# Loading the flipped diagonal tiles of rows 8 to 15 of a graph kernel, with new engine orders

**Profile.** The page is one execution under the profiler, slowest core; times in us unless marked ns, Lnnn a source line. Parts: engine busy times, 40 slices in busy tenths (PEclk is TensorE's granted clock), DMA queues, the critical chain, the costliest instruction groups (busy, mean ns, idle before and its releaser), DMA issues.

```text
span 173.7 us, 3509 instructions; the slowest of 8 cores (171.8 to 173.7 us)
## 1 busy us (share of the span) xinstructions
PE 153.0 (88%) x1008; PEld 69.4 (40%) x1008; DVE 105.4 (61%) x367; ACT 67.4 (39%) x227; POOL 16.1 (9%) x25
## 2 busy tenths in 40 slices
PE   0383989789999999998999999999999999999940
PEld 0351535344545553353333333333333335346620
DVE  2887999689899987175620174473046268504754
ACT  3377799968988658612200121010012110012120
POOL 2000011111116424600000000000000000000000
PEclk9997599999999999999999999999999999999998
DMA  5899999999999869999991000000000000000021
GB/s 73 243 315 311 302 335 325 308 311 339 302 303 310 263 145 341 380 306 327 271 312 67 0 4 0 0 0 4 0 0 2 4 0 0 0 0 4 4 91 30
DMA packets 13074, 27.49 MB, mean 158 GB/s; under 512 B 1920, under 2 KB 6016, under 8 KB 13056
## 3 DMA queue, kind: packets, MB, share of 16 engines
q1 hardware_dynamic: 13056, 27.27, 50.2%
HBM read 26.74 MB, written 0.52 MB: 157 GB/s over the span
## 4 chain that ended last, share of the span: by engine, by line
PE 67%; DMA 10%; SPq 9%; DVE 5%; ACT 4%; issue 3%; POOL 1%; DVEq 0%; ACTq 0%; POOLq 0%
PE acc L468 43%; DMA k_upper<-upper 10%; PE acc L425 6%; SPq L341 5%; PE turned L408 4%; PE acc L428 4%; PE gates L468 4%; SPq L339 3%; PE turned L449 2%; ACT adjacency L545 2%; PE gates L389 1%; PE gates L397 1%; DVE x_residual L756 1%; POOL node_scale L653 1%; PE turned L446 1%
## 5 line engine op out<-in xcount | busy, mean ns | idle before, releaser
L468 PE MATMUL acc<-adjacency,k_upper 128*64 128x512 f32 (+1 forms) x384 | 77.1, 558 | 0.4 <-DVE k_upper L774 0.4
L468 PEld LDWEIGHTS acc<-adjacency,k_upper 128*64 128x64 f32 x384 | 27.0, 137 | 45.9 <-issue 43.6
L701 DVE SCALAR_TENSOR_TENSOR k_upper<-k_upper,adjacency 128x512 f32<-128x512 f32 (+3 forms) x40 | 23.7, 608 | 1.9 <-DVE k_upper L685 0.9
L545 ACT ACTIVATE adjacency<-turned 128x256 f32<-128x256 f32 (+1 forms) x64 | 23.2, 379 | 2.4 <-PE turned L408 2.4
L428 PE MATMUL acc<-k_upper,degree_h 128*64 128x512 f32 (+3 forms) x80 | 22.9, 544 | 0.4 <-ACT degree_h L572 0.3
L685 DVE TENSOR_TENSOR k_upper<-k_upper,adjacency 128x512 f32<-128x512 f32 (+3 forms) x36 | 21.0, 597 | 3.3 <-DMA k_upper<-upper 3.3
L535 ACT ACTIVATE adjacency<-gates 128x512 f32<-128x512 f32 (+3 forms) x40 | 20.8, 542 | 4.0 <-PE gates L389 3.6
L795 DVE SCALAR_TENSOR_TENSOR k_upper<-turned,k_upper 128x64 f32<-128x64 f32 x32 | 5.0, 221 | 27.7 <-PE turned L449 27.7
L553 ACT ACTIVATE product_out<-acc 128x512 f32<-128x512 f32 (+1 forms) x8 | 4.6, 569 | 43.7 <-PE acc L468 43.2
L408 PE MATMUL turned<-ident,k_upper 128*128 128x128 f32 x120 | 18.8, 289 | 1.2 <-DVE k_upper L701 0.9
L425 PE MATMUL acc<-adjacency,degree_h 128*64 128x512 f32 (+3 forms) x72 | 18.9, 531 | 0.2 <-ACT degree_h L572 0.2
(11 more groups left out here) (79 smaller groups left out, 116.6 us busy)
## 6 DMA issues: line engine op xcount, KB each, us to landing
adjacency<-lower SPq DMA_DIRECT2D x10, 512.0 KB, 10.8
k_upper<-upper SPq DMA_DIRECT2D x9, 512.0 KB, 14.8
adjacency<-upper SPq DMA_DIRECT2D x8, 512.0 KB, 13.8
k_upper<-upper SPq DMA_DIRECT2D x7, 256.0 KB, 12.8
adjacency<-upper SPq DMA_DIRECT2D x5, 256.0 KB, 10.7
adjacency<-lower SPq DMA_DIRECT2D x2, 448.0 KB, 10.8
adjacency<-lower SPq DMA_DIRECT2D x2, 384.0 KB, 11.0
adjacency<-lower SPq DMA_DIRECT2D x2, 320.0 KB, 10.7
```

What stands on the lines that cost most here:

```text
L468: m = nc.tensor.matmul(acc_of(n)[a * C:(a + 1) * C, :], h[l][:, j * C:(j + 1) * C], Wt[:, j, c * CH + k0 * P:c * CH + k1 * P], start=(j == ...
L545: copy = nc.scalar.activation(Wt[:, n, first * P:(first + k) * P], turned[:, f % TURNED, at:at + k * P], ACT.Copy, accum_out=rows[:, n, NC ...
L701: nc.vector.scalar_tensor_tensor(out=mine, in0=mine, scalar=1.0, in1=gate_place(m, c), op0=ALU.mult, op1=ALU.mult, accum_out=rows[:, m, c: ...
```

**Starting point.**

| what | before |
|---|---|
| median of the timed runs | 174.24 us |
| the profiled execution, device time | 175.56 us |
| span of its slowest core (core 3) | 173.7 us |
| TensorE busy | 153.0 us (88%) |
| VectorE busy | 105.4 us (61%) |
| ScalarE busy | 67.4 us (39%) |
| HBM read over the span | 26.74 MB |
| mean granted TensorE clock, die 0 and die 1 | 0.972, 0.976 |

**Task.**

```python
def gnn0(x, W, U, w_scale):                  # U: 2048 x 16
    Ws = 0.5 * (W + swapaxes(W, -1, -2))
    K = Ws * sigmoid(U @ U.T)
    d = rsqrt(maximum(K.sum(-1), 1e-12))
    return w_scale * einsum('nm,mc->nc', K * d[:, None] * d[None, :], x)

def gnn1(h, adj, W, b, gamma, beta):         # 3 layers
    for l in range(3):
        agg = einsum('ji,jd->id', adj, h @ W[l]) + b[l]
        h = relu(layernorm(agg + h) * gamma[l] + beta[l])
    return h

x = x + gnn0(relu(layernorm(x)), adj, U, w_scale)
out = x + gnn1(relu(layernorm(x)), adj, W, b, gamma, beta)
```

**Change tried.** The host lays out the eight diagonal tiles of rows 8 to 15, transposed, as a further input of 0.52 MB. SyncE loads them in two pieces of four tiles, one ahead of row 8 and one ahead of row 12, into the buffer `product_out`, which is otherwise first written after the contraction. For these rows `add_diagonal` reads the loaded tile, and is called from `add_transposed` ahead of the row's first unit. For rows 0 to 7 the tile is still turned on TensorE. The strings of the three engines' orders are new: they hold eight `w` each fewer, on TensorE and VectorE, and the other letters stand in another order.

```diff
@@ -36,7 +36,7 @@
     return max(lo, (m + 1) * P)
 
 
-def adjacency_mixer(nc, x, upper, lower, U, w_scale, W, bias, gamma, beta, out):
+def adjacency_mixer(nc, x, upper, lower, diagonals, U, w_scale, W, bias, gamma, beta, out):
     fp32, bf16 = mybir.dt.float32, mybir.dt.bfloat16
     ALU = mybir.AluOpType
     ACT = mybir.ActivationFunctionType
@@ -65,6 +65,7 @@
     MORE = QUARTERS - 2
     GATES = 2
     DIAGONAL = 2
+    TURNED_DIAGONALS = HT
     TURNED = 3
 
 
@@ -124,12 +125,12 @@
 
 
 
-    TENSOR_ORDER = ("RLRLgwgggtggggwgggtggttgggwg1gtttg0gtgwtg0gg1tgtwgt1gttg1tgwg0t0gtgw1tggtt0gtwgtg100gwtt"
-                    "t1wgt10ttwttw0101wttgtw1wtt0wt000001l1111")
-    VECTOR_ORDER = ("xRyaRwammaammawsmamvbaammsawammbamamwsaambmamawmsbamamaamwsbmaammsbawmaaammwsbmaammaswba"
-                    "mawmmsabmaswbmaawmmasbmawmawsmsbaawbsmbwsmbsb")
-    SCALAR_ORDER = ("LLUqssssesssssssUssessdesessesesdsseseedsesseedsesseesdesseedssesesdeseeedeseedeedsedsee"
-                    "eedededdd")
+    TENSOR_ORDER = ("RLRgwgggLgggtggwggtgtgtggtgwgtgtg0g1wgtgt10gttgg0wtgtg1gwgtggt0ggwtt1ttg10gtgwtg10tgtgt0"
+                    "1ttgt10ttt010ttt11ttt0000001l1111")
+    VECTOR_ORDER = ("xRRaywammamamwamasmavmambawmsabmaamamwmsambaammswabmamwamamsbaamwmsambaamwmasmabmamasbam"
+                    "ammsabmasmbaammasmbasmabmamsabsmbsbsb")
+    SCALAR_ORDER = ("LLUssssssssUesqssessessessdsesdesseesesdesseessessdsseeessedesdesseseedesedseesedeedeede"
+                    "edeededdd")
 
     def in_order(order):
         seen = dict.fromkeys(order, 0)
@@ -201,6 +202,8 @@
         def by_tile(ap):
             return ap.rearrange("p (t k) -> p t k", k=P)
 
+        flipped_diagonals = G.rearrange("p a k -> p (a k)")
+
         def freed(k):
             return Kt[:, k * T * C:(k + 1) * T * C]
 
@@ -280,6 +283,7 @@
         gated = sem("gated")
         summed = sem("summed")
         diag_turned = sem("diagonal_turned")
+        diag_in = [sem(f"diagonals_in_{i}") for i in range(2)]
         diag_added = sem("diagonal_added")
         k_made = sem("k_made")
         flip_in = sem("flip_in")
@@ -343,6 +347,10 @@
             sp.dma_start(u_in, U.rearrange("p (t r) -> p t r", t=T)).then_inc(u_loaded, 16)
             sp.dma_start(xr[:, :], x).then_inc(x_in, 16)
             for m in range(T):
+                if m >= TURNED_DIAGONALS and m % TC == 0:
+                    i = (m - TURNED_DIAGONALS) // TC
+                    sp.dma_start(flipped_diagonals[:, i * CH:(i + 1) * CH],
+                                 rows_of(diagonals, i * P * CH, CH)).then_inc(diag_in[i], 16)
                 for q in range(len(w_in[m])):
                     load_row(m, q)
             sp.wait_ge(wl_zeroed, 1)
@@ -679,6 +687,8 @@
             def add_transposed(u):
                 m, c = UNITS[u]
                 n = add_cols(m, c)
+                if c == m // TC and m >= TURNED_DIAGONALS:
+                    add_diagonal(m)
                 at, lo = unit_at(m, c) + unit_cols(m, c) - n, TC * (c + 1) * P - n
                 if n:
                     wait_unit_in(dve, m, c)
@@ -686,8 +696,15 @@
 
             def add_diagonal(m):
                 mine = Kt[:, row_at(m):row_at(m) + P]
-                dve.wait_ge(diag_turned, m + 1)
-                nc.vector.tensor_tensor(mine, mine, gates[:, DIAGONAL, 0:P], ALU.add).then_inc(diag_added, 1)
+                if m < TURNED_DIAGONALS:
+                    dve.wait_ge(diag_turned, m + 1)
+                    flipped = gates[:, DIAGONAL, 0:P]
+                else:
+                    at = (m - TURNED_DIAGONALS) * P
+                    wait_unit_in(dve, m, m // TC)
+                    dve.wait_ge(diag_in[at // CH], 16)
+                    flipped = flipped_diagonals[:, at:at + P]
+                nc.vector.tensor_tensor(mine, mine, flipped, ALU.add).then_inc(diag_added, 1)
 
             def times_gate(u):
                 m, c = UNITS[u]
@@ -1001,10 +1018,17 @@
             blocks.append(np.concatenate(whole + [a[max(lo, beside):hi, mine].T], axis=1))
         return np.concatenate([block.reshape(-1) for block in blocks])
 
+    def diagonal_blocks(a):
+
+        rows = range(a.shape[1] // 2, a.shape[1], P)
+        tiles = np.stack([a[m:m + P, m:m + P].T for m in rows]).reshape(2, -1, P, P)
+        return np.ascontiguousarray(tiles.transpose(0, 2, 1, 3)).reshape(-1)
+
     def lower_blocks(a):
         return np.concatenate([a[m * P:(m + 1) * P, lo:hi].reshape(-1) for m, lo, hi in lower_pieces(a.shape[1])])
 
-    cores = [{"x": by_partition(x[b]), "upper": upper_blocks(adj[b]), "lower": lower_blocks(adj[b]), **shared}
+    cores = [{"x": by_partition(x[b]), "upper": upper_blocks(adj[b]), "lower": lower_blocks(adj[b]),
+              "diagonals": diagonal_blocks(adj[b]), **shared}
              for b in range(CORES)]
     nc = build_program({n: a.shape for n, a in cores[0].items()}, cores[0]["x"].shape)
     r = run_bass_kernel_spmd(nc, cores, core_ids=list(range(CORES)))
```

**Effect.** Run time went up by 2.1%.

The changed kernel takes 177.96 us (median of 4 runs, 177.37 to 178.86) where the kernel before takes 174.12 us (median of 4): a ratio of 1.0213, with a 95% interval of 1.0176 to 1.025. It is slower by 2.1%, outside the forecast range.

What follows compares the result with a forecast made beforehand. The prediction took TensorE's own work to bound rows 8 to 15. 174.2 us less 1.6 for eight turns gave 172.6 us, with the added load's delay absorbed and nothing for the new orders; range 171.2 to 174.2.

Steps and rivals of the forecast that it cites:

- nothing was counted for the new orders: All three engines' sequences: the new orders were given no gain or loss, as TensorE was busy 29.5 of 30 us.
- eight turns worth 1.6 us: Rows 8 to 15, TensorE: removing eight diagonal turns at 0.2 us each on the chain saves about 1.6 us.
- TensorE's own work sets the pace: Rows 8 to 15, 40 to 70 us: TensorE, busy 29.5 of 30 us, bounds the kernel; VectorE is busy 27.1.
- The way to the other side: Rows 8 to 15: loads up to 1.7 us later stall VectorE and TensorE, giving 174.8 us; no separate chance given.

**Why the prediction was wrong.**

**What set the time.** The kernel is slower because the entries of the three engines' orders stand elsewhere; the load by itself and the input cost nothing that can be measured. With the load and the turns gone but the old orders, the kernel took 174.72 us (1.0033 of before); with the new orders 177.96 us (1.0213); with the new orders and the tiles inside another input 177.91 us; with the input passed in and never read 174.76 us. So the new orders, put in beside the load, cost 3.1 us, 1.8%. A bit over half of that lies inside the cores' spans, and the waits below belong to it; the rest lies between the spans and the device time, and its cause stays open (see the end of this part).

**The step that failed outright: nothing was counted for the new orders, "since TensorE has hardly an idle moment to fill".** An order can fill idle moments, and it can make them. A busy engine in a written sequence stays busy because each entry's operands are there when its turn comes. In the changed kernel TensorE is idle for 1.56 us from 50 to 70 us (mean of eight cores, as all such figures here), before for 0.38 and with the load and the old orders for 1.10. The timeline of TensorE on core 5 of the changed kernel, and then the ends of VectorE's products (start, us, engine, line, operation, and in brackets the idle time before it):

```profile
61.33 0.33 PE L416 MATMUL turned<-ident,k_upper 128*128 128x128 f32 x1
62.12 1.06 PE L416 MATMUL turned<-ident,k_upper 128*128 128x128 f32 x8 [0.46 <-ACT adjacency L553]
63.11 0.32 PE L433 MATMUL acc<-adjacency,degree_h 128*64 128x128 f32 x1
...
66.28 0.30 PE L416 MATMUL turned<-ident,k_upper 128*128 128x128 f32 x1 [0.30 <-ACT adjacency L553]
```

```profile
61.78 0.08 DVE L718 DVE_READ_ACCUMULATOR k_upper<-k_upper,adjacency 128x1 f32 x1
...
65.94 0.08 DVE L718 DVE_READ_ACCUMULATOR k_upper<-k_upper,adjacency 128x1 f32 x1
```

The profile puts both waits down to ScalarE's copy (L553). But the tiles of the turns share three buffers, so that a turn waits only for the copy of the third turn before it, and these copies had ended by 60.9 and 65.0 us. The product that the turns need ended at 61.86 and at 66.02 us, and TensorE resumed 0.26 us later each time, at 62.12 and 66.28. A wait that the profile itself gives to L718 on this core has about the same distance (57.35 to 57.60 us). So the releaser is VectorE: the turns stand right behind the products. The matmuls that start at 63.11 us, 128 columns first, are row 9's contraction, whose features ScalarE had finished by 60.2 us:

```profile
59.80 0.35 ACT L580 ACTIVATE degree_h<-degree_h,node_scale 128x64 f32<-128x64 f32 x1 [0.16 <-POOL node_scale L661]
```

Ready work stood behind a waiting turn. The Trainium skill, "TensorE: Matmul & The Clock Gate", section "The mechanism" of Part 3, says that matmuls start and end in program order; the trace agrees, with 0.46 us idle in front of a contraction that was ready.

VectorE is late in part because the new orders make it wait too, and earlier. From 40 to 50 us it is busy for 8.45 us with the new orders, 9.37 us with the old orders and the load, and 8.92 and 9.39 us in two profiles of the order of before (means of eight cores). What it waited for on core 5 in this stretch, with the new orders and then with the old ones and the load (us in total, times, longest):

```profile
DVE k_upper L718 <- DVE k_upper L695: 0.5, 2, 0.2
DVE k_upper L707 <- PE gates L405: 0.5, 1, 0.5
DVE twice_degree L726 <- DVE k_upper L718: 0.3, 2, 0.2
```

```profile
DVE k_upper L716 <- DVE k_upper L705: 0.2, 1, 0.2
DVE twice_degree L724 <- DVE k_upper L716: 0.2, 1, 0.2
```

The first line is the multiplication by the gate (L718) right behind the addition that it needs (L695), the second a diagonal addition (L707) behind its turn on TensorE.

**Where the loss lies.** With the new orders from 48 us on alone, TensorE was idle for 1.92 us from 50 to 70 us and the kernel took 1.0046 of before; with the new orders up to 48 us alone 1.0168; with their start to 30 us alone 1.0065, and all but that start 1.0196. All but the one with the new tail alone have a stall of 1.1 to 1.3 us where the two orders meet, so these probably say too much of the parts. In the spans of the cores, the tail alone costs 0.54 us and the orders up to 48 us 2.47, some 1.2 of it without that stall (an estimate); all of the new orders cost 1.73 us. The loss is spread, and a good part of it seems to arise before 48 us.

**One part of it is the start, and there TensorE's clock.** The first contraction starts at 26.6 us (mean of eight cores) and at 23.8 us with the old start, and the stretch at half the clock moves. Windows on core 5 of the changed kernel, then of the kernel with the old orders and the load (busy times of TensorE, its weight loads, VectorE, ScalarE, GpSimd; clock; share and GB/s of the transfers):

```profile
14.00:16.00 2.00, 0.80 (x4) 0.34 (x4) 1.68 (x4) 1.95 (x4) 0.00 (x0) 1.00 1.00 331
16.00:18.00 2.00, 0.98 (x3) 0.14 (x2) 1.33 (x5) 2.00 (x6) 0.00 (x0) 0.55 1.04 352
18.00:20.00 2.00, 1.39 (x5) 0.85 (x5) 1.90 (x7) 0.63 (x2) 0.00 (x0) 0.50 0.92 287
20.00:22.00 2.00, 2.00 (x11) 1.81 (x11) 1.89 (x4) 1.74 (x9) 0.00 (x0) 0.50 1.01 332
22.00:24.00 2.00, 2.00 (x10) 0.88 (x8) 1.83 (x4) 1.73 (x8) 0.00 (x0) 0.74 1.02 332
```

```profile
14.00:16.00 2.00, 1.57 (x5) 0.40 (x4) 1.86 (x5) 1.75 (x7) 0.00 (x0) 0.80 1.05 335
16.00:18.00 2.00, 0.94 (x4) 0.38 (x3) 1.48 (x5) 1.13 (x2) 0.00 (x0) 0.50 0.94 325
18.00:20.00 2.00, 1.80 (x7) 0.91 (x6) 1.68 (x6) 1.52 (x4) 0.00 (x0) 0.50 0.99 314
20.00:22.00 2.00, 2.00 (x10) 1.47 (x9) 1.86 (x4) 2.00 (x7) 0.00 (x0) 0.50 0.97 316
22.00:24.00 2.00, 1.38 (x9) 0.65 (x7) 1.93 (x4) 1.65 (x6) 0.85 (x1) 1.00 1.01 345
```

The granted clock falls from 2.4 GHz (1.00) to 1.2 GHz (0.50) behind a stretch with gaps, and with the new start it does so later, so that it lasts into the time when TensorE has no gap left. Over the eight cores the clock from 20 to 30 us is 0.860 after the change and 0.949 with the old orders and the load, while from 10 to 20 us, where TensorE waits anyway, it is 0.906 and 0.814. In every profile with the new start it is 0.800 to 0.860 from 20 to 30 us, and in every one with the old start 0.897 to 0.949. Four turns take 1.08 us at the lower level and 0.67 as the higher one returns:

```profile
20.09 1.08 PE L416 MATMUL turned<-ident,k_upper 128*128 128x128 f32 x4
...
22.91 0.67 PE L416 MATMUL turned<-ident,k_upper 128*128 128x128 f32 x4
```

For a stretch that is full, the difference of the means is worth up to 0.9 us (0.089 of 10 us), an estimate. The new start alone cost 1.0065 of before where the load with the old orders had 1.0033; that the clock, and not another wait, makes this is only argued, as no run held the clock fixed.

**The term that was mis-sized: eight turns worth 1.6 us.** The forecast took 0.2 us for each. Cores 5 of the kernel before and of that with the load and the old orders happen to be in step when the first turn is left out (a group of contractions at 47.62 and at 47.66 us), and can be read against each other. Before, then with the load:

```profile
51.05 1.47 PE L408 MATMUL turned<-ident,k_upper 128*128 128x128 f32 x12
...
60.92 0.27 PE L425 MATMUL acc<-adjacency,degree_h 128*64 128x128 f32 x1
...
64.94 0.63 PE L408 MATMUL turned<-ident,k_upper 128*128 128x128 f32 x4 [0.26 <-ACT adjacency L545]
...
66.88 4.83 PE L425 MATMUL acc<-adjacency,degree_h 128*64 128x512 f32 x21
```

```profile
50.98 1.47 PE L416 MATMUL turned<-ident,k_upper 128*128 128x128 f32 x12
...
60.52 0.27 PE L433 MATMUL acc<-adjacency,degree_h 128*64 128x128 f32 x1
...
64.67 0.63 PE L416 MATMUL turned<-ident,k_upper 128*128 128x128 f32 x4 [0.43 <-ACT adjacency L553]
...
66.50 4.83 PE L433 MATMUL acc<-adjacency,degree_h 128*64 128x512 f32 x21
```

By 60.9 us four turns have brought the kernel with the load from 0.04 us behind to 0.40 us ahead, 0.11 us each in a full pipeline: about half of the forecast. By 66.9 us all eight have it 0.38 us ahead, so the last four gave nothing, and the wait behind VectorE's product grew from 0.26 to 0.43 us. Over the eight cores TensorE's idle time from 50 to 70 us rose from 0.38 us (0.33 in a second profile) to 1.10: nearly all of what eight turns at 0.1 us free. The spans of the cores did not change (171.43 and 171.44 us, the means of all executions).

**"TensorE's own work sets the pace" held only as long as it had that much work.** VectorE was busy for 9.59 of 10 us from 50 to 60 us, and behind the missing turns it is what the last rows wait for. With the load and the old orders, but VectorE's eight additions of the loaded tiles left out and TensorE's work the same, the spans of the cores fell by 0.8 us (170.65 against 171.43 us, ten executions each, without overlap) and TensorE's idle time from 1.10 to 0.56 us; the kernel took 0.998 of before against 1.0033, with intervals that overlap. The forecast had both engines' rows in hand and priced only one.

**The way to the other side** was rightly looked for in the new orders and wrongly sized: the rival priced late loads (1.7 us for 0.52 MB) at 174.8 us. The load alone cost nothing that can be measured. Single cores show waits for it or for the rows behind it: with the load and the old orders VectorE waited 0.4 to 0.9 us for upper rows on four of eight cores between 44 and 68 us, and the slowest core of the changed kernel waited 1.57 us once:

```profile
48.08 1.29 DVE L695 TENSOR_TENSOR k_upper<-k_upper,adjacency 128x512 f32<-128x512 f32 x2 [1.57 <-DMA k_upper<-upper]
```

The kernel before has such waits too (1.4, 1.3 and 1.1 us on three of its cores), so they aren't put down to the added bytes.

**What stays open.** The layers' first matmul starts 1.6 us later than with the old orders and the load (78.11 and 76.51 us), and the mean of the cores' spans over all executions is 1.7 us longer (173.16 and 171.43 us), while the time is 3.1 us longer. The rest, about 1.5 us, lies between the device time and the slowest core's span. This distance is 2.31 to 5.06 us in the changed kernel's executions, with a median of 3.8, 2.3 us with the load and the old orders, and 1.95 us in the kernel before. With the new orders, the turns back on TensorE and no load it is 1.92 us, so the new orders without the load did not widen it there; whether it takes the two together isn't shown, as that kernel had entries of its own. The profiled spans do not show what fills it, and no run was made for it. How the loss divides between the sections of the orders is an estimate, since all but one of the kernels that mix old and new orders have a stall of their own.

**What to carry to other kernels.**

When a change removes work from the busiest engine and makes the orders of all engines anew, run the two apart: the load with the old orders was neutral here, and the new orders beside it cost 1.8%. Before counting work saved on an engine, look at the second busiest in that stretch (VectorE, 9.6 of 10 us): what the first saves beyond the distance between them can come back as a wait, as 0.7 of 0.8 us did here. In a written order put ready, long work (a contraction) in front of an entry that needs another engine's newest product, and when a wait is put down to a releaser, compare its end with the ends of the other operands.

**What had not been expected of the hardware.**

A turn in a full sequence costs TensorE 0.11 us though the row shows 312 ns for one, since neighbours overlap. The device time of the changed kernel lay 2.3 to 5.1 us above its slowest core's span, where that of before lay 1.8 to 2.0 us above. And with the eight turns back in TensorE's new order, each three places ahead of the first entry that needs its row, the kernel took 185.07 us: 7.1 us above the changed kernel for eight turns of 0.1 us. VectorE waited 8.0 us for the turned tiles there from 48 to 88 us on one core.
